# Transposes for the patch table four chunks ahead of the offset convolution, with contiguous copies on GpSimd

### Which function is being tuned?

```python
om = conv3x3(x, offset_w) + offset_b          # 27 channels at each of 64 x 64 positions
o1, o2, m = om[:, :9], om[:, 9:18], om[:, 18:27]
mask = sigmoid(m)
py, px = grid + 3x3 taps + offsets            # real-valued sample points
val = bilinear(x, py, px)                     # four corners, weighted
out = einsum('bckhw,ock->bohw', val * mask, weight) + bias
x = x + relu(batch_norm(out))
```

### Which lines change?

TensorE's `turn` is split: transposes of `xn` stay in it, and the offsets' part becomes `by_position`. The transposes of chunks 0 to 3 stand ahead of the first convolution, and those of chunk c + 4 behind convolution c. The contiguous copy into `xst` goes from ScalarE to GpSimd, ahead of its two iotas. VectorE evacuates chunks 0 and 1 after its second low part, chunks 2 and 3 after its third, and each later chunk after the offsets of the chunk four before it; its loops are unrolled.

```diff
@@ TensorE, layer3_prepare
                     last.then_inc(s["xt_ps"], 1)
+
+                def by_position(c):
+                    u = c % 2
                     pe.wait_ge(s["oc_ev"], NCH * n + c + 1 + 2)
                     pe.wait_ge(s["ot_ev"], NCH * n + c + 1)
...
+                for c in range(4):
+                    turn(c)
                 for c in range(NCH):
                     wait_alone(pe, s["xl_rdy"], 8 * n + 4 + min(c // 2 + 2, 4))
                     convolve(c)
                     if c:
-                        turn(c - 1)
-                turn(NCH - 1)
+                        by_position(c - 1)
+                    if c + 4 < NCH:
+                        turn(c + 4)
+                by_position(NCH - 1)
@@ ScalarE, layer3_prepare
-                        act.wait_ge(s["xt_ps"], NCH * n + c + 1)
-                        A(as_rows(xst[:, u, :]), rows(c), ACT.Copy).then_inc(s["xs_rdy"], 1)
@@ VectorE, layer3_prepare
-                low_part(2 * n + 1, range(4))
-                with dve.Fori(0, NCH // 2) as j:
-                    for u in range(2):
-                        c = j * 2 + u
-                        dve.wait_ge(s["xt_ps"], NCH * n + c + 1 + 2)
-                        if not_first(n):
-                            dve.wait_ge(s["conv_ps"], T * n)
-                        v.tensor_copy(cols(xt, c), TR[u][:]).then_inc(s["xt_ev"], 1)
-                        dve.wait_ge(s["ot_ps"], NCH * n + c + 1 + 2)
-                        v.tensor_copy(cols(regq, c, TB * NOFF), MX[u][:, 0:TB * NOFF]).then_inc(s["ot_ev"], 1)
+                def turned(c):
+                    dve.wait_ge(s["xt_ps"], NCH * n + c + 1 + 2)
+                    if not_first(n):
+                        dve.wait_ge(s["conv_ps"], T * n)
+                    v.tensor_copy(cols(xt, c), TR[c % 2][:]).then_inc(s["xt_ev"], 1)
+
+                low_part(2 * n + 1, (0, 1))
+                turned(0)
+                turned(1)
+                low_part(2 * n + 1, (2,))
+                turned(2)
+                turned(3)
+                low_part(2 * n + 1, (3,))
+                for c in range(NCH):
+                    dve.wait_ge(s["ot_ps"], NCH * n + c + 1 + 2)
+                    v.tensor_copy(cols(regq, c, TB * NOFF), MX[c % 2][:, 0:TB * NOFF]).then_inc(s["ot_ev"], 1)
+                    if c + 4 < NCH:
+                        turned(c + 4)
@@ GpSimd, layer3_prepare
+                for c in range(NCH):
+                    wait_alone(pool, s["gn_xn"], 4 * (4 * n + 3) + c // 2 + 1)
+                    pool.wait_ge(s["xt_ps"], NCH * n + c + 1)
+                    g.tensor_copy(as_rows(xst[:, c % 2, :]), rows(c)).then_inc(s["xs_rdy"], 1)
                 wait_alone(pool, s["xa"], NCH * (n + 1) + 2)
```

### What did one profiled run look like?

How to read it: one execution, slowest core, us unless ns; L and a number is a source line. 1 busy time by engine, 2 the same in 40 slices (tenths; PEclk the granted TensorE clock), 3 DMA queues, 4 the chain that set the end, 5 groups by cost and what they waited for, 6 DMA issues and landing times.

```text
span 4357.7 us, 77131 instructions
## 1 busy us (share of the span) xinstructions
PE 3668.3 (84%) x26737; PEld 2295.7 (53%) x26737; DVE 3459.3 (79%) x7009; ACT 2028.2 (47%) x4605; POOL 2214.1 (51%) x2459
## 2 busy tenths in 40 slices
PE   4999789879999969969999968978999977983555
PEld 2666534347777624436777733435777753432444
DVE  5999687579999768759999957858999957764666
ACT  2444432346666542246666742235666653232333
POOL 3444440058878550028878732007887834004775
PEclk9999889889999979979999988989999988986555
DMA  1000100164555300055455400034555510007776
GB/s 46 11 11 11 28 0 0 39 168 147 153 149 156 102 0 1 0 157 151 148 154 151 129 25 1 0 109 140 155 151 153 150 58 0 0 20 198 216 220 176
DMA packets 206470, 401.53 MB, mean 92 GB/s; under 512 B 23090, under 2 KB 121805, under 8 KB 204585
## 3 DMA queue, kind: packets, MB, share of 16 engines
q0 software_dynamic: 92160, 302.06, 23.6%
q1 hardware_dynamic: 113906, 94.92, 7.5%
q10 hardware_dynamic: 54, 0.01, 0.0%
HBM read 337.36 MB, written 59.53 MB: 91 GB/s over the span
## 4 chain that ended last, share of the span: by engine, by line
PE 42%; DVE 26%; issue 11%; POOL 10%; POOLq 4%; DVEq 3%; ACT 2%; DMA 1%; SPq 1%; ACTq 0%
PE bank L657 11%; DVE val L1214 8%; PE bank L519 8%; DVE mxc L1177 6%; DVE xl L1237 4%; POOL G L1578 3%; DVE val L1224 2%; PE bank L683 2%; POOLq L1553 2%; PE bank L699 2%; PE bank L446 2%; PE bank L719 2%; PE bank L542 1%; POOL regq L1578 1%; PE bank L485 1%
## 5 line engine op out<-in xcount | busy, mean ns | idle before, releaser
L1589 POOL TENSOR_TENSOR xl<-pt 128x192 bf16<-128x192 f32 (+1 forms) x1024 | 678.4, 663 | 444.2 <-PE bank L519 216.7
L838 ACT ACTIVATE pt<-bank 128x512 f32<-128x512 f32 x1024 | 608.2, 594 | 575.4 <-PE bank L488 345.7
L1578 POOL DMA_INDIRECT G<-patch_table,idx x576 | 591.6, 1027 | 192.7 <-issue 114.7
L519 PEld LDWEIGHTS bank<-vt,pt 128*128 128x128 bf16 x8192 | 548.7, 98 | 242.6 <-ACT pt L838 3.9
L1177 DVE TENSOR_REDUCE mxc<-bank 128x1 f32<-128x512 f32 x896 | 608.1, 680 | 35.0 <-PE bank L446 33.1
L519 PE MATMUL bank<-vt,pt 128*128 128x129 bf16 (+1 forms) x8192 | 633.2, 220 | 1.1 <-ACT osb L846 1.1
L1237 DVE TENSOR_TENSOR xl<-pt 128x320 bf16<-128x320 f32 (+1 forms) x1024 | 506.0, 495 | 73.2 <-PE bank L519 54.7
L1360 DVE SCALAR_TENSOR_TENSOR G<-xn,vec,G 128x512 f32<-128x512 f32 x736 | 521.9, 749 | 47.2 <-issue 40.7
L1563 POOL TENSOR_TENSOR rs<-ve,mhalf 128x4 f32<-128x4 f32 x32 | 33.7, 1054 | 824.9 <-ACT ve L974 824.9
L519 PE MATMUL bank<-vt,xl 128*128 128x129 bf16 x4096 | 401.4, 221 | 12.1 <-DVE xl L1237 11.8
L657 PE MATMUL bank<-vt,val 128*128 (+1 forms) x1152 | 374.7, 391 | 19.5 <-DVE xl L1152 19.5
(11 more groups left out here) (253 smaller groups left out, 7196.9 us busy)
## 6 DMA issues: line engine op xcount, KB each, us to landing
patch_table<-valt SPq DMA_DIRECT2D x64, 512.0 KB, 6.8
G<-patch_table,idx POOLq DMA_INDIRECT x576
x_cur<-in_x SPq DMA_DIRECT2D x4, 2048.0 KB, 7.6
xl<-in_x SPq DMA_DIRECT2D x32, 256.0 KB
attn_out<-ob SPq DMA_DIRECT2D x32, 256.0 KB, 2.6
x_store<-x_cur SPq DMA_DIRECT2D x4, 2048.0 KB, 6.3
xr<-x_store SPq DMA_DIRECT2D x32, 256.0 KB
out<-fo SPq DMA_DIRECT2D x32, 256.0 KB
```

What stands on the lines that cost most here:

```text
L519: last = mm(O[t // 2][:, c0:c0 + width], image[:, at % ring, t * 128:(t + 1) * 128], vhl[:, values, st, 0:width], start=(st == 0 and part ...
L838: A(pt[:, at % PT_RING, :], ST[at % ST_RING] if n else ST_FIRST[at % 3], ACT.Exp, scale=SCALE).then_inc(s["exp_done"], 1)
L1578: g.indirect_dma_start(out=patches(j, k), out_offset=None, in_=table[:], in_offset=bass.IndirectOffsetOnAxis(ap=idx[:, j * K1 + k:j * K1 + ...
L1589: g.tensor_tensor(pl[:, at % PL_RING, 0:stop], pt[:, at % PT_RING, 0:stop], ph[:, at % PT_RING, 0:stop], ALU.subtract).then_inc(s["pl_p"], 1)
```

### How long did it take before?

| what | value |
|---|---|
| time, median of 3 | 4359.32 us |
| profiled execution: time / span | 4359.41 us / 4357.7 us |
| busy: PE, DVE, ACT, POOL | 84%, 79%, 47%, 51% |
| chain that ended last | PE 42%, DVE 26%, issue 11%, POOL 10%, POOLq 4%, DVEq 3%, ACT 2%, DMA 1% |
| 3903.0 to 3916.3 us (last offset stage, its start) | PE busy 5.58 us, granted clock 0.50 |
| 3916.3 to 3942.0 us (its rest) | PE busy 25.25 us, granted clock 1.00 |
| 3942.0 to 3956.5 us (indices of the last sample) | DVE busy 12.61 us, PE 0 |
| 3966.7 us to the end (tail) | POOL busy 278.72 us in 391.00 us |

### What was expected?

Bound first by TensorE, then, after the last sample only, by the DMA writing the patch table. From 4359.3 us, 10.0 off for the last sample and 0 for each of three between samples gave 4349.3 us, range 4341 to 4355.

### Faster or slower?

Run time stayed within half a per cent, down by 0.26%.

The changed kernel takes 4346.36 us (median of 9 runs, 4342.72 to 4349.94), the kernel before 4357.87 us in the 9 runs beside them (4353.37 to 4363.23). The ratio is 0.9974, with a 95% interval of 0.9965 to 0.9983: 11.5 us, or 0.26%, faster (0.17% to 0.35%). The forecast time was 4349 us, in a range of 4341 to 4355. The profiled executions have spans of 4347.0 and 4357.7 us, 10.7 us apart.

The account below looks back on a forecast made before the run.

Parts of the forecast that it names:

- The stage keeps its length: Offset stages: first convolution near 3914.5 instead of 3911.6, paid back later; last sample's offsets complete near 3941.8 us, as before.
- Nothing between samples: Between samples: gathers wait only for their own issue, so an earlier table gives nothing, 3 x 0 us.
- The table: Last sample's patch table: 8.4 MB, 34 us at 245 GB/s; halves start near 3916 and 3932, complete near 3952.
- The sum: Whole kernel: 4359.3 - 10.0 - 3 x 0 = 4349.3 us, the 10 us from earlier gathers after the last sample.
- The way to the other side: Four offset stages: GpSimd copies delay VectorE, low-clock transposes, each 4 us longer, 4365 us; chance 0.05 of over 0.2% slower.

### Why was the prediction right?

**Main cause.** Before, the first gather of the last sample's tail waited for the patch table's DMA until 3966.70 us, 10 us longer than for VectorE's indices and weights. The change copies the transposed input out earlier, so the table's transfers are issued from 3915.21 us on instead of 3929.98; the table is then complete before the weights, and the first gather starts at 3956.57. The tail behind it keeps its length (390.43 against 391.00 us). With the changed order kept but the last sample's table held back by 13 us, the kernel took 4354.79 us against 4346.36; with nothing of the change but no table written for the last sample, it took 4345.71 us. Beside these two runs the kernel before took 4356.39 us.

**The stage keeps its length: held, in the four stages together.** The forecast was that early transposes delay the first convolution and that the engine makes this up later, so that the last sample's offsets are complete near 3941.8 us. The trace has 3941.84. TensorE works without a gap in both kernels, from the first convolution on, and its work was moved and not reduced. The first convolution was forecast at 3914.5 and came at 3914.21, 2.64 us later than before. From VectorE's first low part (`xl = xn - xh`) to the last offset copy the four stages took 33.97, 33.69, 33.94 and 33.96 us before, and 33.73, 34.12, 34.17 and 33.75 after. The first three, entered as 0 each, sum to -0.24 + 0.43 + 0.23 = +0.42 us. That is no more than the lengths vary: with the new order they lie between 33.7 and 34.2 us in the three traces that have it, with the old one between 33.5 and 34.0 in two. From the first convolution to the last offset copy the last stage takes 27.63 us instead of 30.40, which makes up for the later start. Two things shorten it. Four groups of transposes, about 0.5 us each there, are no longer in it. And the engine reaches the high clock after less convolution: the shorter matmul records begin 1.59 us after the first convolution (3915.80 - 3914.21), against 4.98 us before (3916.55 - 3911.57). The price is that the early groups take 1 us each, at a granted clock of 0.50.

**Nothing between samples: held.** The forecast was that an earlier table gives nothing where the next sample's attention follows, because the first gather there was released by its own issue and not by the table. Before the change, the first of those tables had been issued by 901.85 us and its first gather came at 923.01 us. With the tables of samples 0 to 2 held back by about 13 us within the stage, the changed kernel took 4345.84 us, against 4346.36 with early ones.

**The table: the size was good to 1 us.** It was forecast from 8.4 MB at 245 GB/s, with a first half at 3916 and a second at 3932, and an end near 3952. The copies of the halves ended at 3915.12 and 3932.30 us. The share of busy DMA engines in the changed kernel, in slices of 1.875 us from 3895, falls near 3953. So about 3 us were left until the weights were done at 3956.25 us. In this view each digit is a slice, in tenths (9 is 90% or more):

```profile
DMA  0003993000059999999999999996999103667777
```

**The sum: 10.0 us forecast, 11.5 measured, 10.7 in the two profiled executions.** The 10.7 are 10.21 in the distance from the first low part of the last stage to the first gather (58.69 against 48.48), 0.57 from a tail that is a little shorter, less 0.08 from a stage that began later. The forecast took the tail to keep its length exactly. The 0.57 us come from one pair of traces, and the tails of all five kernels lie between 390.34 and 391.00 us, so whether the change shortens it is open. In 25 further runs the kernel before had a median of 4356.39 us, and against that the difference is 10.0 us; so the fit to 10.0 us is not a fit to a tenth, and the other 1.5 us are not explained beyond the spread of the medians. The forecast time, 4349.3 us, is 2.9 us above the measured 4346.36: half from that difference, half from a starting value (4359.32 us, of 3 runs) above the median of 9 (4357.87).

**The way to the other side did not come.** The forecast gave a small chance to GpSimd's copies and VectorE's low parts holding each other up, which would make each stage 4 us longer. The low parts took 1.21 to 1.23 us (1.23 before), and the first four copies 0.59 us each, since ScalarE, which writes their inputs in turn, released them alternately: copies at 3906.99 and 3909.26, low parts at 3908.09 and 3910.37. Only the pair of copies at 3913.56 us, which overlapped a low part and VectorE's copies into `xt`, took 1.48 us instead of 1.17, and TensorE did not wait for it. Putting the copies on another engine alone was not tried.

### What carries over to other kernels?

When several things release a consumer, find for each stage which comes last and how far behind it the next one is: that distance, here 10 us between the table's DMA and VectorE's weights, caps what an earlier producer can give. An identical stage repeated four times was worth 10 us once and nothing three times, because only at the end had the consumer no other work to do while it waited. Work that feeds a long transfer belongs ahead of work of equal length that feeds short steps, even where this makes the engine that does both no faster.

### What did the runs show of the hardware?

A single profiled span ranks kernels of this size badly. VectorE's first low part of the last stage came at 3908.01, 3908.09, 3902.46, 3906.76 and 3901.77 us in the five kernels, a spread of 6.3 us that arose ahead of it. The first and the last of these are the kernel before and the one that only leaves out the last table; up to that point they are the same, and they lie 6.24 us apart. The tail took 390.3 to 391.0 us in all. The medians and the distances within a stage agreed with each other; the spans alone would have put the kernel without its last table 6.6 us ahead of the changed one (4340.4 against 4347.0), where the medians differ by 0.65 us.

VectorE can be held up by GpSimd where both read and write the on-chip memory at once. Between samples, in the changed kernel, one cast without and with GpSimd beside it:

```profile
893.98 0.31 DVE L1445 CAST regq<-regq 128x288 f32<-128x288 int32 x1
...
898.63 1.15 POOL L1553 TENSOR_TENSOR regk<-xst,regk 128x512 bf16<-128x512 f32 x1 [0.17 <-issue]
898.70 1.25 DVE L1445 CAST regq<-regq 128x288 f32<-128x288 int32 x1
```

A cast of 0.31 us takes 1.25 us and ends 0.17 us after GpSimd's subtraction. The whole index work took 14.26 us behind the last sample (3941.99 to 3956.25 us), where GpSimd is idle, and 20.37 us between samples (891.85 to 912.22 us). Its part before GpSimd begins its own casts at 897.85 us took 6.09 us in both places. The Trainium skill describes it in "SBUF — State Buffer", in the section on the two separate sides, as an exclusive lock on a port pair that one of the two engines holds for a whole instruction; the trace agrees, by the 1.25 us and where they end.
